# Attention kernel: late V blocks one slot later, class work up to the end of a pass, a respread last pass, and V stored two groups at a time

## What was changed

It does four things. The late V block of a group runs in the slot after the one that projects K from this group, the last one behind the sixteenth slot. The class row's blocks begin one slot later, and their last one, with the last V block, fills steps 242 to 253, which held little before. In the last pass the one-matmul blocks R are put between longer blocks; for this, Z writes to `vst2` in place of `oT`. In the prologue V is stored for two groups at a time, out of a staging buffer twice as long, and the loads of the second pair's weights and of the late V weights are issued at groups 14 and 15 in place of 10 and 13.

```diff
 def third(h, s):
     if s < 4:
-        return ("Q", h + 1, s), 8
+        return [(("Q", h + 1, s), 8)]
     if s < 8:
-        return ("NQ", h + 1, s - 4), 1
-    if s < 12:
-        more = (8, 1, 0, 0)[s - 8] if h + 1 < HP else 0
-        return ("C1", h, s - 8), 16 + more
-    return ("C2", h, s - 12), 16
+        return [(("NQ", h + 1, s - 4), 1)]
+    if s == 8:
+        return []
+    if s < 13:
+        more = (8, 1, 0, 0)[s - 9] if h + 1 < HP else 0
+        return [(("C1", h, s - 9), 16 + more)]
+    return [(("C2", h, s - 13), 16)]
...
-            if h < VPASS:
-                todo.append((("V", h, g), 8 * late_v(h, g)[1]))
-            todo.append(third(h, g))
+            if g and h < VPASS:
+                todo.append((("V", h, g - 1), 8 * late_v(h, g - 1)[1]))
+            todo.extend(third(h, g))
             spread(h, SLOT * g + 1, todo, SLOT - 1, SLOT - 1)
         at(241, h, ("NK", h + 1, NG - 1), 0, 1)
-        at(245, h, ("BC", h + 1), 0, 2)
-        at(248, h, ("C3", h), 0, 1)
+        spread(h, 242, [(("C2", h, 3), 16)], 4)
+        at(246, h, ("BC", h + 1), 0, 2)
+        if h < VPASS:
+            spread(h, 247, [(("V", h, NG - 1), 8 * late_v(h, NG - 1)[1])], 7)
+        at(254, h, ("C3", h), 0, 1)
...
     spread(h, 67, early(3)[2:] + [(("G", 0), 8), (("G", 1), 8), (("Z", 0), 4)]
-           + rest(0, 1, 2, 3) + early(4)[:1] + [(("G", 2), 1)] + early(4)[1:]
-           + [(("G", 3), 1)] + early(5) + [(("G", 4), 1)] + early(6)[:2]
-           + [(("G", 5), 1)] + early(6)[2:] + rows(0, 1) + early(7), 61)
-    spread(h, 131, [(("Z", 1), 4)] + rows(2, 3) + rest(4, 5, 6, 7)
-           + [(("M", 0), 8), (("M", 1), 8)] + rows(4, 5)
-           + [(("M", 2), 8), (("M", 3), 8)] + rows(6, 7)
-           + [(("E", k), 4) for k in range(8)], 61)
+           + early(4)[:2] + rest(0) + early(4)[2:] + rest(1) + [(("G", 2), 1)]
+           + early(5)[:2] + rest(2) + [(("G", 3), 1)] + early(5)[2:] + rest(3)
+           + early(6)[:2] + [(("G", 4), 1)] + early(6)[2:] + rows(0, 1)
+           + [(("G", 5), 1)] + early(7), 61)
+    spread(h, 131, rows(2, 3) + [(("M", 0), 8), (("Z", 1), 4)] + rest(4)
+           + [(("M", 1), 8)] + rest(5) + [(("M", 2), 8)] + rest(6)
+           + [(("M", 3), 8)] + rows(4) + rest(7) + rows(5)
+           + [(("E", k), 4) for k in range(4)] + rows(6, 7)
+           + [(("E", k), 4) for k in range(4, 8)], 61)
...
-            def v_store(g):
-                e.wait_ge(vev, 4 * (g + 1))
+            def v_store(k):
+                e.wait_ge(vev, 8 * (k + 1))
+                o = k % 2 * 3120
                 e.dma_start(
-                    out=vscr[1:4, :, g * 520:(g + 1) * 520].rearrange(
+                    out=vscr[1:4, :, k * 1040:(k + 1) * 1040].rearrange(
                         "h p x -> p h x"),
-                    in_=vst[:, (g % 2) * 1560:(g % 2) * 1560 + 1560].rearrange(
-                        "p (h x) -> p h x", h=3)).then_inc(d_vo[g % 2], 16)
+                    in_=vst[:, o:o + 3120].rearrange(
+                        "p (h x) -> p h x", h=3)).then_inc(d_vo[k % 2], 16)
...
-                if g:
-                    v_store(g - 1)
+                if g and g % 2 == 0:
+                    v_store(g // 2 - 1)
...
-                if g == 10:
+                if g == 14:
                     e.dma_start(out=wkq_s[1][:], in_=wkq[1]).then_inc(
                         d_wkq[1], 16)
-                if g == 13:
+                if g == 15:
                     e.dma_start(out=wv1, in_=wv[:, 4096:8192]).then_inc(
                         d_wv1, 16)
...
                 elif kind == "Z":
-                    e.tensor_copy(oT[tt][:, 0:512], pb[:, 0:512]
+                    e.wait_ge(d_v2[tt], 8 * VPASS * NG)
+                    e.tensor_copy(vst2[tt][:, 0:512], pb[:, 0:512]
                                   ).then_inc(pr_free, 1)
...
             def evac_values(g, tl):
                 v = 4 * g + tl
-                if tl == 0 and g >= 2:
-                    e.wait_ge(d_vo[g % 2], 16 * (g // 2))
+                if tl == 0 and g >= 4 and g % 2 == 0:
+                    e.wait_ge(d_vo[g // 2 % 2], 16 * (g // 4))
...
-                if j == (183 if h + 1 < HP else 35):
+                if j == (199 if h + 1 < HP else 35):
                     e.wait_ge(pr_free, BLK["C1", h, 3] + 1)
```

More of the change, by code:

```diff
@@ L65, in side_blocks @@
     cost = {"V": 0.5, "C1": 0.28, "C2": 0.2, "T": 0.3, "X": 0.3, "U": 0.3,
-            "Z": 0.3, "R": 2.0}
+            "Z": 0.3, "R": 1.5}
     def put(*name):
@@ L400, in head_cols @@
         def head_cols(t, g, tl):
-            o = (g % 2) * 1560
-            return t[:, o:o + 1560].rearrange(
-                "p (h t a x) -> p h t a x", h=3, t=4, a=2)[:, :, tl, :, 0:64]
+            o, tl = g // 2 % 2 * 3120, g % 2 * 4 + tl
+            return t[:, o:o + 3120].rearrange(
+                "p (h t a x) -> p h t a x", h=3, t=8, a=2)[:, :, tl, :, 0:64]
         TRN = {("X", 10): 0, ("X", 11): 1, ("T", 12): 2, ("T", 13): 3,
@@ L497, in vb_load @@
                     if hp < 4:
-                        e.wait_ge(d_vo[i], 16 * 8)
+                        e.wait_ge(d_vo[i], 16 * 4)
                     else:
@@ L531, in sync_program @@
                 xg_load(NG + i)
-            v_store(NG - 1)
+            v_store(NG // 2 - 1)
             e.wait_ge(d_sp[0], 16 * 6)
@@ L570, in gpsimd_program @@
             e.memset(ones2[:], 1.0).then_inc(consts, 1)
-            for t in (vst[:, 0:3120], Vb[0][:], vst2[0][:], vst2[1][:]):
+            for t in (vst[:, 0:6240], Vb[0][:], vst2[0][:], vst2[1][:]):
                 e.memset(t.rearrange("p (k x) -> p k x", x=65)[:, :, 64:65],
@@ L889, in tail_side @@
                     k = tt % 4 * 128
-                    i = e.matmul(p[:], oT[tt // 4][:, k:k + 128],
+                    i = e.matmul(p[:], vst2[tt // 4][:, k:k + 128],
                                  wp_s[:, o:o + 512], start=True, stop=True)
@@ L1532, in vector_program @@
                     elif kind == "V":
-                        values_take(h, s)
+                        values_take(h, name[2])
                     elif kind == "NK":
```

## What the kernel has to compute

```python
x = x + attn(layernorm(x), w_qkv, w_proj, b_proj)   # x: [2, 8192, 1024], 16 heads of 64
n = layernorm(x)
gates = softmax over the top 2 of (n[:, 0, :] @ Wr.T)  # 8 experts, of the first ("class") row
x = x + n + weighted                                # by rank-64 experts A, Bw with those gates
# attn: q, k rotated (rope); softmax(q k^T / 8) v; @ w_proj + b_proj
```

## The kernel as it stood

| | |
|---|---|
| time, median of 3 runs | 2470.74 us (2462.07 to 2573.9) |
| the profiled execution's own time | 2460.31 us |
| its span, slowest core | 2458.8 us (cores 2447.8 to 2458.8) |
| ScalarE busy | 2305.1 us (94%) |
| TensorE busy | 2227.0 us (91%) |
| VectorE busy | 747.1 us (30%) |
| 2048 exponentials (L1735) | 2088.8 us, from 238.9 us on |
| ScalarE idle ahead of them | 47.2 us, 42.2 of it until scores were done |
| chain that ended last | ACT 45%, PE 37%, issue 12%, DVE 3%, DMA 2% |

### Profiler output for the unedited kernel

The page is one execution under the profiler, slowest core; times in us unless marked ns, Lnnn a source line. Parts: engine busy times, 40 slices in busy tenths (PEclk is TensorE's granted clock), DMA queues, the critical chain, the costliest instruction groups (busy, mean ns, idle before and its releaser), DMA issues.

```text
span 2458.8 us, 67858 instructions; the slowest of 8 cores (2447.8 to 2458.8 us)
## 1 busy us (share of the span) xinstructions
PE 2227.0 (91%) x25647; PEld 1140.2 (46%) x25937; DVE 747.1 (30%) x1701; ACT 2305.1 (94%) x2433; POOL 486.8 (20%) x395
## 2 busy tenths in 40 slices
PE   5988999999999999899999999899999889888998
PEld 2443444544444444444444444444444444444444
DVE  5885222223222322222222221232222211134225
ACT  6987999999999999999999999999999999989982
POOL 2221221122111211122111221121112212212020
PEclk9999999999999999999999999999999999999999
DMA  9998354324332443335442544354434431301012
GB/s 247 269 285 243 104 163 116 103 74 146 118 101 75 134 137 111 91 83 147 118 110 66 161 110 109 69 127 124 119 97 118 140 105 65 90 19 36 36 36 103
DMA packets 104274, 289.19 MB, mean 118 GB/s; under 512 B 26635, under 2 KB 41101, under 8 KB 86934
## 3 DMA queue, kind: packets, MB, share of 16 engines
q1 hardware_dynamic: 99638, 265.43, 36.7%
q0 software_dynamic: 4320, 19.40, 3.9%
HBM read 255.20 MB, written 40.08 MB: 120 GB/s over the span
## 4 chain that ended last, share of the span: by engine, by line
ACT 45%; PE 37%; issue 12%; DVE 3%; DMA 2%; ACTq 1%; SPq 0%; DVEq 0%; POOL 0%; POOLq 0%
ACT PT L1735 42%; PE O L821 11%; PE S L801 11%; PE PR L684 4%; PE PR L990 2%; PE VP L729 2%; PE PR L840 1%; ACT PT L1628 1%; DMA x<-xb 1%; DVE t L1194 1%; PE PR L693 1%; PE PR L874 1%; ACTq L425 1%; DMA vscr<-Vb 1%; ACT xg L1652 1%
## 5 line engine op out<-in xcount | busy, mean ns | idle before, releaser
L1735 ACT ACTIVATE PT<-S,Mb 128x1024 bf16<-128x1024 f32 x2048 | 2088.8, 1160 | 47.2 <-PE S L804 42.2
L801 PE MATMUL S<-Qb,Kb 64*128 64x512 bf16 x2048 | 787.4, 385 | 136.5 <-ACT PT L1735 103.0
L821 PE MATMUL O<-Vb,PT 128*128 128x65 bf16 x16384 | 862.9, 196 | 5.0 <-DVE oqm L1318 3.0
L821 PEld LDWEIGHTS O<-Vb,PT 128*128 128x128 bf16 x16384 | 618.3, 98 | 471.8 <-issue 471.7
L804 PE MATMUL S<-Qb,Kb 64*128 64x512 bf16 x2048 | 802.0, 392 | 0.0
L588 POOL TENSOR_TENSOR t<-sh,sin 128x512 f32<-128x512 f32 x160 | 203.1, 1269 | 1506.2 <-DVE sh L1188 1506.2
L801 PEld LDWEIGHTS S<-Qb,Kb 64*128 64x128 bf16 x2048 | 189.7, 93 | 593.8 <-issue 570.9
L684 PE MATMUL PR<-xg,wkq 128*128 128x512 bf16 x1056 | 354.0, 385 | 7.4 <-ACT xg L1652 1.3
L1188 DVE LOAD_MASK_SELECT sh<-PR x160 | 2.2, 14 | 820.8 <-PE PR L684 619.3
L990 PE MATMUL PR<-wp_s,xg 128*128 128x256 bf16 x1024 | 180.5, 272 | 17.2 <-DVE t L1194 16.6
L804 PEld LDWEIGHTS S<-Qb,Kb 64*128 64x128 bf16 x2048 | 189.5, 93 | 0.1
(11 more groups left out here) (172 smaller groups left out, 1145.0 us busy)
## 6 DMA issues: line engine op xcount, KB each, us to landing
xg<-xscr SPq DMA_DIRECT2D x112, 1024.0 KB, 7.9
x<-xb SPq DMA_DIRECT2D x64, 512.0 KB, 10.5
cos<-cosK SPq DMA_DIRECT2D x112, 256.0 KB, 3.3
sin<-sinK SPq DMA_DIRECT2D x112, 256.0 KB, 4.3
xscr<-xg SPq DMA_DIRECT2D x16, 1024.0 KB, 12.6
Vb<-vscr SPq DMA_DIRECT2D x28, 520.0 KB, 8.3
xres<-xb POOLq DMA_DIRECT2D x16, 512.0 KB, 4.1
out<-xp SPq DMA_DIRECT2D x16, 512.0 KB, 2.6
```

Source lines behind the costliest of these rows:

```text
L801: e.matmul(s[:, 0:512], k[0:64, kt * 128:(kt + 1) * 128], q[0:64, qc * 512:(qc + 1) * 512], start=True, stop=True, tile_position=(0, 0))
L821: i = e.matmul(OA[ab][:, j * 65:(j + 1) * 65], PT[J % 4][:, ab * 512 + j * 128: ab * 512 + (j + 1) * 128], Vb[h % 2][:, kt * VW + ab * 65: ...
L1735: e.activation(out=PT[J % 4][:], in_=S[J % 2][:], func=AF.Exp, bias=Mb[h % 2][:, qc:qc + 1], scale=LAM).then_inc(exp_done, 1)
```

## Expected

ScalarE's exponentials bound the kernel; only idle time between them (47.2 us) and the prologue could move. Gains of 8 + 6 - 1 + 2.5, about 15 us off 2462, gave 2447, eased to 2450 us, range 2434 to 2468.

## Timing with the edit

The edit saved 0.53% of the run time.

The changed kernel takes 2447.89 us (median of 6 runs, 2446.49 to 2450.34). Its ratio to the kernel before is 0.9947, with a 95% interval of 0.993 to 0.9964: about 13 us less. Ratios, and the times of the experiments, leave out runs in which one die ran at a lower clock; the kernel before had several of those, so its median of 6 runs, 2466.4 us, is not what they are taken from. The profiled execution took 2448.43 us, its slowest core 2446.8 us, the others 2439.2 us or more.

A forecast was written before the change was run, and what follows sets the result against it.

The forecast's parts named there:

- ScalarE's exponentials set the pace, and only its idle time can move: First to last of 2048 exponentials: ScalarE paces at about 1.02 us each; 47.2 us idle and the prologue can move.
- About 1.2 us back at each of seven borders, 8 us, by a clock that stays up: Ends of passes: class values and a V block fill TensorE's thin stretch, about 1.2 us back per border, 8 us.
- the same work leaves the middle of the pass, which gains little: Middle of a pass: the work moved to the pass's end leaves here, with little gain; no size given.
- A seventh border that gains like the others: Border between pass 6 and the last pass: counted among seven borders, about 1.2 us back.
- The last pass gives back 6 us for spread blocks: Last pass: ScalarE waits 10.2 us for scores behind one-matmul blocks in a row; spreading them gives back 6 us.
- two hand-overs: Last pass: M behind the evacuation of X 3, X 4 behind its normalising, close in the new order; about 1 us lost.
- The store of V costs 2.5 us: Prologue: one evacuation waits 2.44 us for a store of V; twice the slack removes it, 2.5 us gained.
- The strongest way to the other side: Start of first pass: late weight loads make TensorE stand some 10 us, nothing else recovered, about 2472 us; no chance given.
- what would not arrive: Whole kernel: part of the summed gain will not come, so the forecast is 2450 us in place of 2447.

## Looking back

### Why the prediction was right

**The main cause.** Between passes TensorE had a stretch of some 14 steps with little but scores and outputs, while the slots before were full. The change moves work out of the full slots into that stretch, and in passes 0 to 5 this is worth 11.6 us (1596.6 to 1585.0 us, median of the cores). With this order alone, on the kernel before, the six passes were 11.1 us shorter; with only the last V block of a pass moved into the empty steps, 9.5 us.

It works in two ways. One is the clock: TensorE's granted clock fell to its lower level at 46 of 48 borders before and at 5 after, and useless matmuls in the empty steps, with only one other matmul moved, made the six passes 4.1 us shorter, with the clock still falling at 10 borders. The other is the relief of the slots that work left, by difference 5.7 to 7.5 us of the 11.6 (an estimate: 11.6 less 4.1, or less the 5.9 us that six borders without a fall would give, at 0.37 us lost in place of 1.35). With the last V block moved alone it is shown: the steps 224 to 251 that the block left lost 0.82 us less a pass, and with the useless matmuls, where the block stayed, no less than before. In the changed kernel it is read from the places alone. Counted as the time between the starts of two exponentials beyond 0.997 us, the median, steps 16 to 251 lose 0.88 us less per pass; 0.36 of it lies in steps 121 to 135, now without a class block, 0.48 in steps 181 to 210, where the class row's exponential stood and stands, and why that one costs less is not shown. Steps 252 to 255 and the next 0 to 15 lose 0.88 us less per border, which holds the clock's part and also the first slot, now without a V block.

The Trainium skill (TensorE: Matmul & The Clock Gate, What's actually happening) has this clock at one of two levels, 1.2 or 2.4 GHz, by how busy the engine has been; the records here agree, with no value but 0.5 and 1.0 on any core.

Point by point:

- *ScalarE's exponentials set the pace, and only its idle time can move.* Right: its idle time ahead of them fell from 47.2 to 35.9 us, and what comes behind the last one stayed within 0.2 us of 74.6 us.
- *About 1.2 us back at each of seven borders, 8 us, by a clock that stays up.* The mechanism was right, and its size per border about so: steps 252 to 255 and 0 to 15 lost 0.88 us less. The six passes gave more, 11.6 us, because the step "the same work leaves the middle of the pass, which gains little" failed: the emptier slots gave about as much as the clock, or more.
- *A seventh border that gains like the others.* Wrong. Pass 6 has no V block to fill its end, and there was little to win: before, the clock fell at this border too, on all 8 cores, but steps 252 to 255 and 0 to 15 lost only 0.41 us there, against 1.35 us at the others. The pass became 5.3 us longer. The class row's last VectorE operations now came while GpSimd added the output bias, four additions of 2.31 us; they took up to 2.37 us in place of 0.24 us, and the bounds of the next pass, behind them in VectorE's queue, kept ScalarE waiting for 5.69 us. With GpSimd's additions begun after the bounds, the pass took 259.4 us in place of 265.9 and the kernel 2440.1 us.
- *The last pass gives back 6 us for spread blocks and loses 1 us at two hand-overs.* Wrong: it took 280.2 us in place of 279.3. The cause was read rightly (TensorE waits for VectorE's add and statistics behind one-matmul blocks), and where these had stood in a row, steps 80 to 95, 4.3 us came back. But steps 96 to 127 lost 4.2 us more: spreading the blocks leaves VectorE's work as it was and puts a turn block (U) right behind a pair of them, whose evacuation then waits in the same queue, for 2.45 us in one place. With the two turns put ahead of the pairs, the pass took 275.7 us. The two hand-overs may have cost what was forecast: the stretch that holds them, steps 128 to 175, lost 2.9 us in place of 2.1; this was not tried by itself.
- *The store of V costs 2.5 us.* About right. The two profiled kernels differ by 5.6 us at the first exponential (median core), but the old prologue varies: over four executions with the old store and four with the new one the difference of the means is 3.5 us. A wait for the store could come with more than itself: on the 14 of the 32 cores with the old store on which TensorE's granted clock fell at 204 to 226 us, the first exponential came at 240.3 to 244.7 us, on the others by 238.9. With the two weight loads issued early again, the gain stayed but for 1 us.
- *The strongest way to the other side: the two weight loads land late, and TensorE stands some 10 us at the start of the first pass.* It did not come: pass 0 took 265.6 us in place of 267.5, and with the loads issued early again 265.2.

So 2450 us against 2447.9 is in part luck, a right sum of terms that were partly wrong: the passes 0 to 5 and the prologue gave more than was forecast (17.2 against 7.2 and 2.5), the end of pass 6 and the last pass less (6.2 us lost, against 1.2 and 5 to be gained), and 3 us had been taken off for what would not arrive. What stayed open is the rest of the last pass, where 6.2 us of ScalarE's waits remain with the two turns put ahead, and how much of the gain in the middle of the passes belongs to which of the moved blocks.

### What to carry to other kernels

Where one engine paces a kernel and another feeds it, look for the stretches between stages in which the feeder has nothing but the pace-setter's work: its clock may fall there (here at 46 of 48 borders), and the full slots next to it may be glad to give a block away. Before moving small operations of VectorE, look at what GpSimd does at the new time, and what stands behind them in the queue. When blocks that need a busy engine's answer are spread, ask of each block behind one whether it needs the same engine.

### What the runs showed of the hardware

- VectorE operations on 2x2 to 128x5 elements took 0.70 to 2.37 us beside GpSimd additions of 2.31 us, and 0.15 to 0.24 us without them; a reciprocal and a copy out of PSUM in the same stretch took 0.15 us. The Trainium skill (SBUF — State Buffer, Who interferes with whom) says that VectorE and GpSimd share a pair of ports, locked for a whole instruction, which an operation with two SBUF inputs, or one in a two-port mode, needs too. The trace agrees: a maximum and a product of two SBUF tiles were held up, and so was the scaling of one tile (whether in a two-port mode, no run shows), for up to about one GpSimd instruction, however small they are.
- Matmuls whose sums nobody uses, in seven steps of a pass, made six passes 4.1 us faster: at 46 of 48 borders the granted clock had fallen to 1.2 GHz, with them at 10. In that one execution the steps about a border lost 1.71 us where it fell and 0.37 us where it did not. A fall need not cost as much: at the border of the last two passes of the kernel before it fell on all 8 cores, and the same steps lost 0.41 us.
- In the prologue of before, on five of the seven cores that waited for a store (1.3 to 4.0 us), the granted clock fell soon behind that wait, at 224 to 226 us, and the first exponential of these cores started at 240.7 to 244.7 us, that of the other three at 236.1 to 239.0 us.
